# A gated cross-attention and ternary feed-forward kernel: queries one step earlier, feed-forward statistics and rows in single tiles inside the attention steps

## The diff under test

Queries are normalized seven batches ahead of the step instead of six. In steps 5, 9, 13, 17, 21 and 25 TensorE transposes them ahead of values and denominators instead of behind them, and ScalarE copies them out ahead of its next query and of `nmaxT` instead of behind both; step 1 stays as it was. VectorE makes the statistics of feed-forward groups 0 and 1 and the rows of group 0 in pieces of one or two tiles, ahead of the reciprocal of steps 20 to 30; the rows of group 1 come behind step 32 instead of 33. GpSimd computes the two deviations behind steps 25 and 31 instead of 29 and 32.

```diff
-STATS_AHEAD, Q_AHEAD, BIAS_AHEAD = 12, 6, 3
+STATS_AHEAD, Q_AHEAD, BIAS_AHEAD = 12, 7, 3
-EARLY_Q = {0: (4, 5, 6)}
+EARLY_Q = {0: (4, 5, 6), 1: (7,), 2: (8, 9)}
+GROUP_STATS = (((20, 0), (20, 1), (22, 2), (22, 3)), ((25, 0), (27, 1), (28, 2), (29, 3)))
+GROUP_VARIANCE = (24, 30)
+GROUP_ROWS = ((26, 0), (27, 1), (28, 2), (29, 3))
+        def queries_late(i):
+            return queries_of(i) is not None and i == 1
...
 # GpSimd
-                if i == B - 3:
-                    group_deviation(0)
-                if i == B:
-                    group_deviation(1)
+                if i - 1 in GROUP_VARIANCE:
+                    group_deviation(GROUP_VARIANCE.index(i - 1))
...
 # ScalarE, step(i)
+                if queries_of(i) is not None and not queries_late(i):
+                    transposed_queries(queries_of(i))
                 for b in q_of(i):
                     queries(b)
...
-                if queries_of(i) is not None:
+                if queries_late(i):
                     transposed_queries(queries_of(i))
...
 # VectorE
+            def group_pieces(i):
+                for n in range(2):
+                    for at, t in GROUP_STATS[n]:
+                        if i == at:
+                            group_stats(n, range(t, t + 1))
+                    if i == GROUP_VARIANCE[n]:
+                        dve.wait_ge(s_fstats, n + 1)
+                        group_variance(n)
+                for at, t in GROUP_ROWS:
+                    if i == at:
+                        group_norm(0, range(t, t + 1))
...
                     nc.vector.tensor_tensor(X[:, b], proj(i), X[:, b], ALU.add).then_inc(s_x1, 1)
+                group_pieces(i)
                 if batch(i - VALUES_LATE):
...
-                if i == B - 4:
-                    group_stats(0)
-                    dve.wait_ge(s_fstats, 1)
-                    group_variance(0)
-                if i == B - 2:
-                    group_norm(0)
                 if i == B:
-                    group_stats(1)
-                    dve.wait_ge(s_fstats, 2)
-                    group_variance(1)
-                if i == B + 1:
                     group_norm(1)
...
 # TensorE, step(i)
+                if queries_of(i) is not None and not queries_late(i):
+                    pe.wait_ge(s_smax, GROUPS * i + MAX_PLACE[2])
+                    transposed_queries(queries_of(i))
                 if batch(i - VALUES_LATE):
                     values(i - VALUES_LATE)
                     denominators(i - VALUES_LATE)
-                if batch(i) and (i in SMALL_STEPS + (TURN_FC, TURN_PROJ) or queries_of(i) is not None):
+                if batch(i) and (i in SMALL_STEPS + (TURN_FC, TURN_PROJ) or queries_late(i)):
                     pe.wait_ge(s_smax, GROUPS * i + MAX_PLACE[2])
-                if queries_of(i) is not None:
+                if queries_late(i):
                     transposed_queries(queries_of(i))
```

More of the change, by code:

```diff
@@ L767, in maxima, with group_stats, group_variance, group_norm @@
                                         AX.XY, ALU.max, negate=True).then_inc(s_smax, 1)
+            def group_stats(n, tiles_=range(TG)):
+                wait(dve, s_x1, TG * n + tiles_[-1] + 1)
+                for t in tiles_:
+                    last = nc.vector.bn_stats(fstats[:, t], tiles(n)[:, t])
+                if tiles_[-1] == TG - 1:
+                    last.then_inc(s_fstats, 1)
+            def group_variance(n):
+                for t in range(TG):
+                    last = nc.vector.bn_aggr(fmv[:, t], fstats[:, t])
+                last.then_inc(s_faggr, 1)
+                dve.wait_ge(s_faggr, n + 1)
+                nc.vector.tensor_scalar(fveps[:], fmv[:, :, 1], EPS, None, ALU.add).then_inc(s_fvar, 1)
+            def group_norm(n, tiles_=range(TG)):
+                dve.wait_ge(s_frstd, n + 1)
+                wait(dve, s_fT, n)
+                for t in tiles_:
+                    last = nc.vector.tensor_scalar(xn[:, t], tiles(n)[:, t], fmv[:, t, 0:1], frstd[:, t:t + 1],
+                                                   ALU.subtract, ALU.mult)
+                if tiles_[-1] == TG - 1:
+                    last.then_inc(s_xn, 1)
+            def group_pieces(i):
[9 more added lines that the diff above has]
+                        group_norm(0, range(t, t + 1))
             def step(i):
@@ L800, in step @@
                     nc.vector.tensor_tensor(on[:], pAV[:, 0:SQ], rden[:], ALU.mult).then_inc(s_on, 1)
[L802 to L822, removed]
             def squares(n, ahead):
```

## The computation

```python
# x (32, 128, 128), ctx (32, 77, 128), 16 heads of 8; f32
q = layernorm(x);  k = v = ctx                     # no projections of q, k, v
energy = einsum('nqhd,nkhd->nhqk', q, k);  energy = where(mask == 0, -1e20, energy)
attn = softmax(energy / sqrt(128), axis=3)
x = x + tanh(g_xattn) * (einsum('nhql,nlhd->nqhd', attn, v) @ w_out.T + b_out)
y = layernorm(x)
h = bitlinear(y, w_fc) + gate * (y @ v.T @ fast_b.T @ u.T)     # bitlinear: ternary weights times a row scale
r = maximum(h, 0.0)
out = x + tanh(g_ffn) * bitlinear(r * r, w_proj)               # 128 -> 512 -> 128
```

## Where the time went without the edit

| what | before |
|---|---|
| time, median of 3 | 221.59 us |
| the profiled execution's own time | 220.84 us |
| its span in the trace | 218.7 us |
| PE busy | 200.9 us (92%) |
| DVE (VectorE) busy | 170.5 us (78%) |
| ACT (ScalarE) busy | 125.3 us (57%) |
| POOL (GpSimd) busy | 130.7 us (60%) |
| share of PE, ACT, DVE in the chain that ended last | 62%, 14%, 10% |

### One profiled run, no edit

One profiled execution on the slowest core, in us unless ns is written; L12 is line 12 of the kernel. 1 busy time (PEld: TensorE's weight loads), 2 busy tenths in 40 slices (PEclk: granted clock), 3 DMA queues, 4 the chain that ended last, 5 costly groups with the idle time before them and its releaser, 6 DMA issues.

```text
span 218.7 us, 7951 instructions
## 1 busy us (share of the span) xinstructions
PE 200.9 (92%) x3008; PEld 139.5 (64%) x3008; DVE 170.5 (78%) x494; ACT 125.3 (57%) x237; POOL 130.7 (60%) x207
## 2 busy tenths in 40 slices
PE   7879989899899998999999899689799999999994
PEld 2343655776666766666677677457486687668764
DVE  4887788888898988997888788894688668876652
ACT  1785649759768857866886864354225324522540
POOL 7696799689679669899989877665300111011000
PEclk9995999999999999999999999999999999999999
DMA  6987947542356355310210210000001101110111
GB/s 162 183 158 112 237 115 145 121 126 64 73 144 126 94 118 120 78 29 3 49 40 3 58 29 3 3 3 3 0 1 52 48 0 48 48 46 2 48 48 48
DMA packets 25313, 15.25 MB, mean 70 GB/s; under 512 B 3135, under 2 KB 23712, under 8 KB 25280
## 3 DMA queue, kind: packets, MB, share of 16 engines
q1 hardware_dynamic: 23520, 14.32, 28.2%
q0 software_dynamic: 608, 0.23, 0.7%
q10 hardware_dynamic: 1152, 0.25, 0.7%
HBM read 9.54 MB, written 2.10 MB: 53 GB/s over the span
## 4 chain that ended last, share of the span: by engine, by line
PE 62%; ACT 14%; DVE 10%; issue 7%; DMA 3%; SPq 2%; ACTq 0%; DVEq 0%
PE pAV L1162 12%; PE pAV L1081 8%; PE pST L1154 6%; PE pS L1154 6%; ACT PT L566 5%; PE pAV L1089 5%; PE pS L1041 4%; PE pST L1057 4%; DVE rden L797 4%; ACT KX L541 3%; DMA X<-in_x_dram 3%; PE pS L1116 2%; PE pT L980 2%; DVE nmax L765 2%; PE pST L1052 2%
## 5 line engine op out<-in xcount | busy, mean ns | idle before, releaser
L435 POOL TENSOR_TENSOR PT<-PT 104x256 f32<-104x256 f32 x64 | 46.8, 732 | 22.3 <-ACT PT L566 22.3
L566 ACT ACTIVATE PT<-pST 104x768 f32<-104x768 f32 x64 | 48.4, 813 | 12.8 <-PE pST L1066 12.8
L765 DVE TENSOR_REDUCE nmax<-pS 128x4 bf16<-128x312 f32 x96 | 44.0, 469 | 1.5 <-PE pS L1038 1.4
L797 DVE RECIPROCAL rden<-pAV 128x128 f32<-128x128 f32 x32 | 30.6, 958 | 16.6 <-PE pAV L1089 16.6
L448 POOL TENSOR_TENSOR vx<-CV,headv 104x384 f32<-104x384 f32 x32 | 32.7, 1023 | 3.2 <-issue 3.2
L510 POOL TENSOR_TENSOR frstd<-fveps,minus_half 128x4 f32<-128x4 f32 x6 | 6.0, 1006 | 38.6 <-DVE fveps L814 38.6
L1081 PE MATMUL pAV<-PT,vx 104*32 104x128 f32 x768 | 27.6, 277 | 1.4 <-DVE X L792 1.0
L1041 PE MATMUL pS<-KM,QM 128*128 128x312 bf16 x84 | 23.6, 300 | 5.7 <-DVE nmax L765 5.6
L1162 PE MATMUL pAV<-w2T,r 128*128 128x128 f32 x240 | 28.3, 275 | 0.1
L1162 PEld LDWEIGHTS pAV<-w2T,r 128*128 128x128 f32 x240 | 27.6, 192 | 0.8 <-issue 0.8
L641 ACT ACTIVATE r<-pS 128x512 f32<-128x512 f32 x16 | 9.6, 597 | 30.8 <-PE pS L1154 30.8
(11 more groups left out here) (157 smaller groups left out, 346.9 us busy)
## 6 DMA issues: line engine op xcount, KB each, us to landing
CV<-in_ctx_dram SPq DMA_DIRECT2D x24, 104.0 KB
KM<-KXb SPq DMA_DIRECT2D x28, 78.0 KB, 2.5
out_dram<-X SPq DMA_DIRECT2D x7, 256.0 KB, 2.3
CV<-in_ctx_dram SPq DMA_DIRECT2D x12, 100.0 KB
QM<-QTb SPq DMA_DIRECT2D x28, 32.0 KB, 2.3
CV<-in_ctx_dram SPq DMA_DIRECT2D x16, 52.0 KB
C<-in_ctx_dram SPq DMA_DIRECT2D x1, 616.0 KB
X<-in_x_dram SPq DMA_DIRECT2D x2, 256.0 KB, 3.7
```

What stands on the lines that cost most here:

```text
L435: nc.gpsimd.tensor_tensor(PT2[b % 2][:, pair], PT[b % 2][:, pair, 0], PT[b % 2][:, pair, 1], ALU.add).then_inc(s_PT2, 1)
L566: nc.scalar.activation(PT[b % 2][:, pair].rearrange("r g j q -> r g (j q)"), st[0:JR, pair, 0:NJ * SQ], ACT.Exp, scale=float(D) ** -0.5).t ...
L765: nc.vector.tensor_reduce(nmax[b % 2][:, g, 0:GH], pMaxima[g][:, 0:GK].rearrange("p (j v k) -> p v j k", j=NJ, k=KJ), AX.XY, ALU.max, nega ...
L797: nc.vector.reciprocal(rden[:], pAV[:, SQ:2 * SQ]).then_inc(s_rden, 1)
```

## Expected

From step 20 a loop between TensorE and VectorE, about 3.6 us per plain step, sets the pace. 221.6 - 2.8 - 0.4 + 0.3 + 0.6 = 219.3 us, plus 0.1 for new waits: 219.4 us, range 218.3 to 220.8.

## Timing with the edit

Change in run time: -0.8%.

The changed kernel takes 220.09 us (median of 16 runs) where the kernel before takes 221.56 us in the same comparison. The ratio is 0.992, with a 95% interval of 0.989 to 0.995: about 1.7 us less, by the interval 1.1 to 2.4 us. Some executions of every kernel are slow, at a lower granted clock; medians here are over all executions, ratios and intervals over the others alone, and the traces of the pieces alone, of the kernel without late `vx` and of the repeated change are of slow ones.

What follows compares the result with a forecast made beforehand.

Steps and rivals of the forecast that it cites:

- One term of the sum: Steps 22, 28 and 30, ahead of the reciprocal: pieces fit VectorE's 0.55 us idle or pass it slightly, 0.3 us back.
- another, with the opposite sign: End of the attention steps: group 1's statistics leave, moved rows are shorter, later squares start sooner, 0.4 us saved.
- a loop between TensorE and VectorE: From step 20 on: the kernel runs at this loop's pace, about 3.6 us in a plain step.
- 2.8 us for taking them out: Behind steps 28 and 30: TensorE's 1.74 us wait for statistics and the four rows' 1.04 us both go.
- The end of the attention steps: Ahead of the addition at 155.35 us: group 1's statistics leave, rows there are shorter, squares start sooner, 0.4 us saved.
- The step that failed: Steps 22, 28 and 30: pieces fit the 0.55 us idle or pass it by 0.1 to 0.2 us, 0.3 us back.
- The earlier queries cost 0.6 us: Steps 5 to 25, every fourth: transposes (0.63 us) enter the loop, the wait for bank copies goes, 0.6 us lost in sum.
- Its division among the steps: Steps 9 to 21 lose 0.2 to 0.3 us each; steps 5 and 25 win 0.2 us each.
- The feared slower way: Transposes cost 0.63 us in each of six steps, pieces return only 2 us: 223.4 us; slower by over 1%, chance 0.07.

Runs made afterwards that it cites:

- the kernel without late `vx`: The changed kernel, with GpSimd leaving out `vx` of batches 23 to 31, which use older values: 219.31 us, ratio to before 0.988.
- the repeated change: The whole change measured once more against the kernel before, on one chip with two further runs: 220.26 us against 222.84 us, ratio 0.988.

## Review

### Why the prediction was right, and where a term was mis-sized

The forecast was 219.4 us, with 218.3 to 220.8 us as its range, and the kernel took 220.09 us. The direction and the mechanism of the gain hold. One term of the sum was more than five times too small, and another, with the opposite sign, was about half of what was measured. The first alone moves the forecast to 220.8 us, the edge of the range, so that the time fell inside is in part luck.

Below, the pieces are the single tiles in which VectorE makes the feed-forward statistics and normalized rows ahead of the reciprocal, the earlier queries are the other half of the change, and the time of a step runs from the start of the reciprocal of the step before to the start of its own.

**What brought the gain.** The kernel runs at the pace of a loop between TensorE and VectorE, and what VectorE does between `on` (its product of values and reciprocals) and the next first maximum is in that loop in full. The feed-forward statistics of group 0 stood there behind step 28 and its normalized rows behind step 30, and the forecast gave 2.8 us for taking them out. Measured: the step behind the statistics fell from 5.32 to 3.57 us and the one behind the rows from 4.61 to 3.57 us, 2.79 us together. This is the main cause of the gain. With the earlier queries alone, and statistics and rows left where they were, TensorE's waits of 1.74 and 1.04 us in these two steps stay; with statistics and rows alone in pieces both steps are at 3.57 us.

**The end of the attention steps** was put at 0.4 us. Measured: 0.37 us in step 33 and 0.38 us from there to the end, 0.75 us. The addition to `X` of step 34 no longer stands behind four rows, and the squares and the first projection of the feed-forward part follow it. In the kernel before the rows and the addition stood so, and after the change the addition starts at 158.89 us:

```profile
158.34 1.11 DVE L820 TENSOR_SCALAR xn<-X,fmv,frstd 128x128 f32<-128x128 f32 x4
...
159.36 0.29 DVE L792 TENSOR_TENSOR X<-pAV,X 128x128 f32<-128x128 f32 x1
```

**The step that failed: the pieces fit VectorE's idle time and give back only 0.3 us.** They gave back 1.7 us. Against the kernel with the earlier queries alone the changed kernel takes 0.49 us more in step 24, 0.40 in step 26 and 0.60 in step 28, and 0.10 less in step 25; against the kernel before it takes 0.34 us more in step 30. The forecast priced one row at 0.28 us and the variance at 0.6 us, which holds where GpSimd is idle. Ahead of the reciprocal GpSimd is at work. There a row took 0.33 to 0.97 us, and `fveps`, the four elements of variance plus eps, took 1.12 and 0.61 us, up to the end of a GpSimd operation. With GpSimd's `vx` (the masked values) left out in these steps a row still lasted 0.58 us, now up to the end of another GpSimd operation. The Trainium skill states the mechanism, "SBUF — State Buffer", section "Who interferes with whom": a VectorE operation in a two-port mode, which `tensor_scalar` can enter, and a GpSimd operation exclude each other, and whichever issues first holds the shared ports for its whole instruction. The traces agree that one waits for the other: `tensor_scalar` does, while the statistics keep 0.28 us beside the same `vx`. The rows that would have warned were in the trace of before:

```profile
137.57 0.72 POOL L435 TENSOR_TENSOR PT<-PT 104x256 f32<-104x256 f32 x1 [0.57 <-ACT PT L566]
137.81 0.51 DVE L814 TENSOR_SCALAR fveps<-fmv 128x4 f32<-128x4 f32 x1
...
163.28 0.17 DVE L814 TENSOR_SCALAR fveps<-fmv 128x4 f32<-128x4 f32 x1
```

The same four elements took 0.51 us beside a GpSimd operation and 0.17 us with GpSimd idle.

What hangs on this one operation is shown by taking it off VectorE. With GpSimd adding eps for two groups, the pieces without the earlier queries go from 222.12 us (ratio to before 0.999, interval 0.994 to 1.004) to 218.67 us (0.983, 0.978 to 0.987), and step 24 from 7.00 to 4.61 us. Those 7.00 us explain why the pieces alone brought nothing: what they held up comes to 3.7 us and what they saved to 3.5 us. The whole change goes from 220.26 to 218.73 us on one chip, and its steps 24 and 30 from 5.10 and 3.92 to 4.61 and 3.58 us. The two intervals of the whole change overlap, so for it the steps carry the proof: 0.83 us of the 1.7 us lie in the two steps of `fveps`, the rest in those of the rows.

**The earlier queries cost 0.6 us.** The forecast said that their transposes, now inside the loop, delay six reciprocals by 0.6 us and that the bank they pass through, free earlier, gives back a part. Measured with that half of the change alone: 0.77, 0.68, 0.67, 0.68, 0.52 and 0.57 us later, and 0.56, 0.53, 0.42, 0.21, 0.50 and 1.10 us back in the steps behind. The sum of these is 0.6 us lost, which is what the forecast had. Its division among the steps was another, so the sum came out in part by luck: step 5 loses 0.2 us instead of winning, step 17 loses 0.5 us, step 21 nothing, and step 25 wins 0.5 us. Some of what comes back may be contention again: the operation on the weights in step 21, which the forecast took at 0.80 us, took 0.48 us once it met GpSimd otherwise. No run separates this. The measured time of that half, 1.003 of before with an interval of 0.999 to 1.007, does not settle the loss by itself. And the loss is not there in every kernel: with the pieces and with `fveps` on GpSimd, the kernels with and without the earlier queries take the same (0.9825 and 0.9826 of before).

**The feared slower way** had two halves: the transposes cost 0.63 us in each of six steps with nothing back, and the pieces overrun the idle time so that only 2 us come back. The first did not come, as 3.3 of 3.9 us come back behind the transposes. The second did: 2.79 and 0.75 us saved less 1.7 us are 1.8 us.

**The sum with measured terms:** 221.6 - 2.8 - 0.75 + 1.7 + 0.6 = 220.35 us, against 220.09 us measured. This agreement is closer than it can be trusted. The two traces account for 1.1 us from step 4 on, and over the first 37 us they go the other way by 0.6 us. What makes up the rest of the 1.7 us in the times stays open; it can lie in the first 40 us, where the clock differs from one execution to the next, or in the spread of the times.

**What also stays open** is when a waiting VectorE operation gets its turn. In the changed kernel `fveps` came through behind the second of GpSimd's operations (1.12 us), with the pieces alone only behind the fourth (3.03 us). The operation on the weights in step 21 took 0.81 us with the pieces alone and 1.22 us in a kernel that is the same up to there. No run shows what decides it.

### What to carry to other kernels

A piece fits another engine's idle slot only if it takes there what it takes alone: before a `tensor_scalar` from SBUF to SBUF is moved on VectorE, look at what GpSimd does in that slot, since four elements a row took up to 3.03 us here, as long as four GpSimd operations. Statistics (0.28 us) and the maxima read from PSUM (0.47 us) kept their durations beside GpSimd's work and are the better fill. To judge such a change where the clock moves the total by more than the effect, compare the time from step to step between two traces: here it mostly repeats to 0.02 us.

### What the runs showed of the hardware that was not expected

- A VectorE `tensor_scalar` of 128 x 4 elements took 0.17 us with GpSimd idle and 3.03 us with GpSimd issuing four operations in a row (1.04, 0.75, 0.49 and 1.30 us). The Trainium skill, "SBUF — State Buffer", section "Summary: rules for kernel authors", has the second one to issue wait until the first has finished; here the first had finished at 120.5 us and the wait went on to 122.9 us, so by the measurement the wait can last over several operations.
- GpSimd waits as well: beside the operation on the weights in step 21 of the kernel before (108.14 to 108.94 us) its addition of the bias lasted 0.64 us (from 108.61 us), where it took 0.45 us in the next step; with the pieces alone the same two took 0.81 and 0.64 us.
- Twice TensorE's granted clock was at its lower level (1.2 GHz of 2.4 GHz, for a part of the stretch) just behind a long wait for VectorE: behind 2.35 us (mean 0.58 over 123 to 131 us, pieces alone), and behind 1.74 us (0.59 over 141 to 145 us, queries alone). The same wait of 1.74 us in the kernel before was followed by full clock. In that execution of the pieces alone steps 25 and 26 took 11.0 us, where they take 8.3 us before and 8.6 us with `fveps` on GpSimd; in two other executions of it the mean clock was 0.999. So such a wait can be followed by a low clock that costs more than the wait, but that the wait brings it on is not shown.
